# Scores ahead of the second attention, and a longer end of ScalarE's turn, in the head-group loop of a fused GRU, attention and expert kernel

## The chip, the cores and the metric

One core of a Trainium2 chip runs the whole program. The metric is the device time of one execution in microseconds (us). The engines are TensorE (PE in the profile, with its weight loads as PEld), VectorE (DVE), ScalarE (ACT), GpSimd (POOL) and SyncE (SP), which issues the transfers between memories. Each engine works through its own list of instructions in order and waits on semaphores for the others.

## What is computed

The reference, cut to its core (32 sequences of 32 steps, 256 channels, 32 heads of 64; the sequences are shorter than the attention window, so every head sees plain causal attention):

```python
h  = gru(cond_2048, x)                        # 32 steps, hidden state of 256
q, k, v = h @ Wq.T, h @ Wk.T, h @ Wv.T        # 32 heads of 64
q, k = rope(q), rope(k)
a  = softmax(mask(q @ k.T / 8))               # 32 x 32 scores per sequence and head
x  = x + (a @ v) @ Wo.T + bo
y  = causal_conv1d(x, cond_2048) + b
x  = x + top2_of_8_experts(y)                 # gated feed-forward, 128 wide
```

## The kernel before

The program has five stages: the GRU (to 84 us of the profile), the start of the attention stage (84 to about 116 us), a loop over head groups (to about 272 us), the last group, and convolution and experts (from about 299 us). The change touches the attention stage only.

The 32 heads are worked in 8 groups of 4. A group's 1024 tokens are cut into two halves of 16 sequences. Products that need precision are made of three f16 matmuls (`three`, L467): each operand is split into a rounded f16 head (`..._hi`) and a tail (`..._lo`). Heads are rounded by ScalarE, tails are made by GpSimd (weights, L1420 to L1434) or VectorE (activations). The steps of a group, by the names of the code:

- TensorE `project_qk(j, half, pairs)` (L558): queries (pair 1) or keys (pair 0) of group j into PSUM, 12 matmuls of 128x512 for a pair. For half 0 it waits for the weights' tails (`qk_w_ready`) and until VectorE has added the output projection of group j-2 out of the same PSUM banks (`x2_updated`, L566).
- VectorE `rotate(j, half, pair)` (L1095): products with the sines (L1104) and cosines (L1105). SyncE `swap` (L405) moves the sine products by four transfers each to the other half of the head dimension, and GpSimd `add_products` (L1411, the add is L1417) sums both into keys or queries. The order on GpSimd is `add_products(.,1,0)`, `add_products(.,1,1)`, the weight tails, then `add_products` of half 0 of the group after.
- ScalarE `spread_k(j, half)` (L878): two copies (L883) that place the keys of two heads block-diagonally in `k_bd`.
- TensorE `score(g, half)` (L595): 64 small f32 matmuls (L604) into `ps_s`. They wait for `spread_k` and for the summed queries (`qk_rotated`).
- VectorE `softmax_front` (L1113: mask, maximum, subtract), ScalarE `exponent` (L904), VectorE `softmax_back` (L1135: sum, reciprocal, scale, transpose), ScalarE `spread_p` (L918: four copies into `p_bd`).
- TensorE `project_v` (L578) and ScalarE `take_v` (L913) make the values in four parts.
- TensorE `attend(g, half)` (L611): one small matmul on zeros (L619), then 64 small f32 matmuls (L628) into the two banks of `ps_o`. `attend(g, 1)` waits for `prob_spread` (from `spread_p(g, 1)`) and, as it writes the banks that `attend(g, 0)` wrote, for `o_split` of the first half.
- ScalarE `head_o(g, n)` (L908, the copy is L911) rounds one bank of the attention's output, n = 0, 1 for the first half and 2, 3 for the second; VectorE `tail_o(g, n)` (L1139, L1142) makes the tail and signals `o_split`.
- TensorE `project_o(g, order)` (L634), four products of six matmuls; VectorE `add_o` (L1145, L1150) adds them to `x2`.
- ScalarE `head_qk`, `head_v`, `head_w_o` (L888 to L902) round the next groups' weights as soon as the matmuls that read the old ones are done; GpSimd's tails (L1422 a multiply, L1424 a subtract, for each of four weight pieces) wait for them. SyncE `group` (L418) loads the next weights when the tails are made and issues the first half's `swap` behind the load of the output weights.

All orders are written out by hand, one `group(g)` for each engine, in a loop of six passes (`Fori(0, GROUPS - 2)`); `last_groups` follows for the last two groups. ScalarE's, TensorE's and VectorE's pass g begins where the second half of group g's attention is due. The lists of TensorE and ScalarE are printed below; VectorE's pass (L1153) is:

```python
tail_o(g, 0); tail_o(g, 1); rotate(g + 1, 1, 1); tail_o(g, 2); tail_o(g, 3)
softmax_front(g + 1, 0)
for n in range(4): add_o(g, n, HALF_FIRST)
softmax_back(g + 1, 0); rotate(g + 2, 0, 0); softmax_front(g + 1, 1); rotate(g + 2, 0, 1)
softmax_back(g + 1, 1); rotate(g + 2, 1, 0)
```

Of the kernel before, what the change touches and what calls it, by code (L numbers as in the profile page):

```python
# [109 lines left out]
def block_kernel(nc: bass.Bass, x_t, h0, w_ih, w_hh, gate_bias, w_first, w_qk, w_v, w_o, bo, tables, w_conv, conv_b, out):  # L110
    ctx = ExitStack()
    with ctx:
# [142 lines left out]
        def attended_in(g, half):  # L255

            return ps_s if isinstance(g, int) and (g, half) == (GROUPS - 1, 1) else ps_o
# [208 lines left out]
        def _(pe):  # L466
# [128 lines left out]
            def score(g, half):  # L595

                pe.wait_ge(k_spread, g * 2 + (half + 1))
                pe.wait_ge(qk_rotated, g * 4 + (2 * half + 2))
                for tile in range(TILES_H):
                    for hp in range(HP):  # L600
                        for b in range(TILE_B):
                            seq = half * BH + tile * TILE_B + b
                            at = tile * P + hp * PAIR
                            mm = pe.matmul(ps_s[STEPS * b:STEPS * (b + 1), half, at:at + PAIR],  # L604
                                           q_s[:, hp, seq, :], k_bd[:, hp, seq, :, :], start=True, stop=True,
                                           skip_group_check=True)
                mm.then_inc(scored, 1)
# [3 lines left out]
            def attend(g, half):  # L611

                pe.wait_ge(prob_spread, g * 2 + (half + 1))
                if half == 0:
                    pe.wait_ge(v_ready, g * 4 + 4)
                elif attended_in(g, half) is ps_o:
                    pe.wait_ge(o_split, g * 4 + 2)

                pe.matmul(attended_in(g, half)[0:HEAD_DIM, 0, 0:STEPS], warm[:, 0:HEAD_DIM], warm[:, 0:STEPS], start=True, stop=True,  # L619
                          skip_group_check=True)  # L620
                for hp in range(HP):
                    for tile in range(TILES_H):
                        for e in range(2):
                            head = 2 * hp + e
                            at = (hp * TILES_H + tile) * PAIR
                            for pair in range(2):
                                rows = slice(PAIR * pair, PAIR * (pair + 1))
                                mm = pe.matmul(attended_in(g, half)[HEAD_DIM * e:HEAD_DIM * (e + 1), pair, at:at + PAIR],  # L628
                                               v_s[rows, half * TILES_H + tile, head * HEAD_DIM:(head + 1) * HEAD_DIM],
                                               p_bd[rows, half, tile * PER_GROUP + head, :], start=True, stop=True,  # L630
                                               skip_group_check=True)
                mm.then_inc(attended, 2)

            def project_o(g, order):  # L634

                pe.wait_ge(o_w_ready, g + 1)
                into, more = isinstance(g, int) and g == GROUPS - 1, isinstance(g, int) and g == GROUPS - 2
                for half, m in order:
                    if m == 0:
                        pe.wait_ge(o_split, g * 4 + (2 * half + 2))  # L640
                    if half == 0 and not into:

                        pe.wait_ge(qk_products, g * 4 + (7 + m))
                    for hp in range(HP):
                        at = (WO_LAST_AT if into else WO_AT) + hp * DIM + m * P
                        mm = three(ps_qk[:, 2 * m + half, :], w_hi[:, at:at + P], w_lo[:, at:at + P],
                                   o_hi[:, hp, half * TH:(half + 1) * TH], o_lo[:, hp, half * TH:(half + 1) * TH],
                                   hp == 0 and not into, hp == HP - 1 and not more)
                    mm.then_inc(o_projected, 1)

            def group(g):

                attend(g, 1)
                score(g + 1, 0)
                project_o(g, HALF_FIRST)
                project_qk(g + 2, 0, range(1))
                score(g + 1, 1)
                project_qk(g + 2, 0, range(1, 2))
                pe.wait_ge(v_w_ready, g + 1)
                project_v(g + 1)  # L660
                project_qk(g + 2, 1, range(1))
                attend(g + 1, 0)
                project_qk(g + 2, 1, range(1, 2))

            def last_groups(g):

                attend(g, 1)
                score(g + 1, 0)
                pe.wait_ge(x2_updated, g * 4 + 4)
                project_o(g, HALF_FIRST)  # L670
                pe.wait_ge(v_w_ready, g + 1)
                project_v(g + 1, range(1))
                score(g + 1, 1)
                project_v(g + 1, range(1, 4))
                attend(g + 1, 0)
                attend(g + 1, 1)
                project_o(g + 1, CHANNELS_FIRST)
# [13 lines left out]
            with pe.Fori(0, GROUPS - 2) as g:  # L691
                group(g)
# [102 lines left out]
        def _(act):  # L795
# [82 lines left out]
            def spread_k(j, half):  # L878

                act.wait_ge(qk_rotated, j * 4 + (2 * half + 1))  # L880
                for e in range(2):
                    rows = slice(HEAD_DIM * e, HEAD_DIM * (e + 1))
                    last = nc.scalar.copy(k_bd[rows, :, half * BH:(half + 1) * BH, e, :],  # L883
                                          k_s[rows, :, half * BH:(half + 1) * BH, :])
                last.then_inc(k_spread, 1)
# [18 lines left out]
            def exponent(g, half):  # L904
                act.wait_ge(shifted, g * 2 + (half + 1))
                nc.scalar.activation(scores(half), soft[:, half, :, :], ACT.Exp).then_inc(exp_ready, 1)

            def head_o(g, n):  # L908
                act.wait_ge(attended, g * 4 + (n + 1))
                half, pair = n // 2, n % 2  # L910
                nc.scalar.copy(part_o(o_hi, half, pair), attended_part(g, half, pair)).then_inc(o_headed, 1)  # L911

            def take_v(j, pairs=range(TILES // 2)):  # L913
                for n in pairs:
                    act.wait_ge(v_projected, j * 4 + (n + 1))
                    nc.scalar.copy(v_s[:, 2 * n:2 * n + 2, :], ps_o[:, n % 2, :]).then_inc(v_ready, 1)  # L916

            def spread_p(g, half, blocks=range(TILE_B)):  # L918

                act.wait_ge(prob_turned, g * 2 + (half + 1))  # L920
                for b in blocks:
                    part = slice(STEPS * b, STEPS * (b + 1))
                    last = nc.scalar.copy(p_bd[part, half, :, STEPS * (b % 2):STEPS * (b % 2 + 1)], turned[part, half, :, :])  # L923
                if b == TILE_B - 1:
                    last.then_inc(prob_spread, 1)

            def group(g):
                head_o(g, 0)
                head_o(g, 1)
                head_qk(g + 2, 0)  # L930
                spread_k(g + 1, 0)
                head_o(g, 2)
                head_o(g, 3)
                spread_k(g + 1, 1)
                exponent(g + 1, 0)
                head_qk(g + 2, 1)
                head_v(g)
                head_w_o(g, WO_AT)
                spread_p(g + 1, 0)
                exponent(g + 1, 1)  # L940
                take_v(g + 1)
                spread_p(g + 1, 1)

            def last_groups(g):
                head_o(g, 0)
                head_o(g, 1)
                spread_k(g + 1, 0)
                head_o(g, 2)
                head_o(g, 3)
                spread_k(g + 1, 1)  # L950
                head_v(g)
                head_w_o(g, WO_LAST_AT)
                exponent(g + 1, 0)
                spread_p(g + 1, 0, range(1))
                take_v(g + 1, range(1))
                spread_p(g + 1, 0, range(1, 2))
                take_v(g + 1, range(1, 2))
                exponent(g + 1, 1)
                spread_p(g + 1, 0, range(2, TILE_B))
                take_v(g + 1, range(2, 4))  # L960
                spread_p(g + 1, 1)
                for n in range(4):
                    head_o(g + 1, n)
# [6 lines left out]
            act.wait_ge(pool_set, 1)  # L970
            spread_p(0, 0, range(2))
            take_v(0, range(3, 4))
            spread_p(0, 0, range(2, TILE_B))
            exponent(0, 1)
            spread_p(0, 1)
            with act.Fori(0, GROUPS - 2) as g:
                group(g)
# [587 lines left out]
```

## Time and profile before

| | |
|---|---|
| Median of 3 runs | 384.75 us (383.89 to 386.73) |
| The profiled execution | 384.09 us, of which its span 382.2 us |
| Busy: PE, DVE, ACT, POOL | 357.4, 306.6, 228.8, 199.0 us |
| Mean granted TensorE clock | 0.984 of full speed |

Busy times are sums over the span, and overlap of pipelined matmuls makes a busy TensorE look fuller than it is; what an edit is worth is read from the stage in which it lies. In the rows below, the first number is the start in us from the start of the span, the second the duration; a bracket gives the idle time of that engine just before and what ended it.

### The profile page before, as it was taken

The page shows a single profiled execution, that of the slowest core. Times are in us where ns is not written, and L with a number is a line of the kernel's source. Part 1 is how long each engine was busy: PE and PEld are TensorE (multiplying, and loading weights), DVE is VectorE, ACT ScalarE, POOL GpSimd, SP SyncE. Part 2 cuts the span into 40 slices and gives each one's busy share as a digit, 9 for nine tenths or more (in the row PEclk, how much of TensorE's full clock was granted, in tenths as well). Part 3 has the DMA queues.
Part 4 walks back from the last instruction along what each step waited for, and adds up shares of the span by engine and source line. Part 5 has one row for each costly group of instructions (what it writes and reads, how often), then busy time and mean ns, then how long its engine had stood idle before and what let it go on. Part 6 is the DMA issues. An engine that isn't in the chain of part 4 may idle for free.

```text
span 382.2 us, 19021 instructions
## 1 busy us (share of the span) xinstructions
PE 357.4 (94%) x8005; PEld 256.2 (67%) x8005; DVE 306.6 (80%) x716; ACT 228.8 (60%) x507; POOL 199.0 (52%) x171
## 2 busy tenths in 40 slices
PE   7899999899987999999999999999967999999995
PEld 3788888864645565764665656656546698888884
DVE  2677777779978979979799799798835887988886
ACT  4468888864568477585665774856657354444342
POOL 9345777754726757588479476788686000000000
PEclk9999999999998999999999999999988899999998
DMA  7491000017714344553642544525461200000000
GB/s 278 178 394 67 0 0 0 0 55 158 169 29 92 124 112 96 160 119 72 197 110 82 145 103 146 130 55 157 100 130 27 32 3 3 2 27 28 0 27 27
DMA packets 20742, 34.72 MB, mean 91 GB/s; under 512 B 11376, under 2 KB 12912, under 8 KB 20464
## 3 DMA queue, kind: packets, MB, share of 16 engines
q1 hardware_dynamic: 20304, 34.26, 32.5%
q8 instruction: 15, 0.25, 0.3%
q10 hardware_dynamic: 416, 0.16, 0.2%
q14 instruction: 7, 0.06, 0.0%
HBM read 15.54 MB, written 1.05 MB: 43 GB/s over the span
## 4 chain that ended last, share of the span: by engine, by line
PE 75%; DVE 9%; ACT 4%; issue 3%; DMA 3%; POOL 2%; SPq 2%; DVEq 0%; ACTq 0%; POOLq 0%
PE ps_qk L469 11%; PE ps_qk L470 10%; PE ps_qk L471 10%; PE ps_s L487 5%; PE ps_s L604 5%; PE ps_o L469 4%; PE ps_o L470 4%; PE ps_o L471 4%; PE ps_o L487 4%; PE ps_o L628 3%; PE ps_s L469 3%; PE ps_s L471 3%; PE ps_s L470 3%; PE ps_s L480 2%; SPq L410 2%
## 5 line engine op out<-in xcount | busy, mean ns | idle before, releaser
L1417 POOL TENSOR_TENSOR arena<-arena,w_gru 128x1024 f32<-128x1024 f32 x16 | 37.4, 2355 | 37.4 <-DMA w_gru<-arena 37.3
L923 ACT COPY p_bd<-turned 32x512 f32<-32x512 f32 x64 | 39.4, 615 | 18.9 <-DVE turned L1133 18.3
L469 PE MATMUL ps_qk<-hs_hi,w_lo 128*128 128x512 f16 (+2 forms) x132 | 49.0, 374 | 0.4 <-DVE hs_lo L1185 0.3
L471 PE MATMUL ps_qk<-hs_hi,w_hi 128*128 128x512 f16 (+2 forms) x132 | 48.9, 373 | 0.0
L470 PE MATMUL ps_qk<-hs_lo,w_hi 128*128 128x512 f16 (+2 forms) x132 | 48.9, 373 | 0.0
L1417 POOL TENSOR_TENSOR arena<-conv_bd,xT 128x1024 f32<-128x1024 f32 x16 | 37.8, 2362 | 17.6 <-DMA xT<-conv_bd 17.6
L883 ACT COPY k_bd<-arena 64x1024 f32<-64x1024 f32 x32 | 33.3, 1042 | 21.8 <-POOL arena L1417 21.6
L469 PE MATMUL ps_o<-w_hi,hs_lo 128*128 128x256 f16 x128 | 35.2, 275 | 3.5 <-POOL w_lo L1424 3.5
L469 PE MATMUL ps_s<-o_hi,w_lo 128*128 (+1 forms) x128 | 34.9, 273 | 0.5 <-DVE arena L1305 0.5
L470 PE MATMUL ps_o<-w_lo,hs_hi 128*128 128x256 f16 x128 | 35.2, 275 | 0.0
L471 PE MATMUL ps_o<-w_hi,hs_hi 128*128 128x256 f16 x128 | 35.2, 275 | 0.0
L471 PE MATMUL ps_s<-o_hi,w_hi 128*128 (+1 forms) x128 | 34.9, 273 | 0.0
L470 PE MATMUL ps_s<-o_lo,w_hi 128*128 (+1 forms) x128 | 34.9, 273 | 0.0
L1104 DVE TENSOR_TENSOR conv_bd<-ps_qk,tab 128x1024 f32<-128x1024 f32 x16 | 19.5, 1222 | 16.2 <-PE ps_qk L471 16.2
L916 ACT COPY v_s<-ps_o 128x512 f32<-128x512 f32 x32 | 18.6, 585 | 16.9 <-PE ps_o L471 16.6
L1394 POOL CAST hs_hi<-stateT 128x64 f32 (+1 forms) x31 | 14.7, 473 | 20.8 <-DVE stateT L1090 20.8
L1017 ACT CAST k_bd<-arena 128x256 f16<-128x256 f32 x32 | 13.0, 405 | 20.6 <-DVE arena L1305 20.6
L469 PE MATMUL ps_qk<-o_hi,w_lo 128*128 128x512 f16 x64 | 24.8, 387 | 0.2 <-DVE o_lo L1142 0.2
L470 PE MATMUL ps_qk<-o_lo,w_hi 128*128 128x512 f16 x64 | 24.8, 387 | 0.0
L471 PE MATMUL ps_qk<-o_hi,w_hi 128*128 128x512 f16 x64 | 24.4, 381 | 0.0
L469 PEld LDWEIGHTS ps_qk<-hs_hi,w_lo 128*128 128x128 f16 x132 | 12.8, 97 | 16.4 <-DVE x L1150 1.9
L471 PEld LDWEIGHTS ps_qk<-hs_hi,w_hi 128*128 128x128 f16 x132 | 12.9, 98 | 15.1
(180 smaller groups left out, 1050.4 us busy)
## 6 DMA issues: line engine op xcount, KB each, us to landing
w_gru<-arena SPq DMA_DIRECT2D x64, 128.0 KB, 2.5
xT<-conv_bd SPq DMA_DIRECT2D x64, 128.0 KB, 2.3
raw_qk<-w_qk_dram SPq DMA_DIRECT2D x6, 512.0 KB, 3.3
arena<-w_first_dram SPq DMA_DIRECT2D x1, 2520.0 KB, 10.3
arena<-w_first_dram SPq DMA_DIRECT2D x1, 2100.0 KB, 15.1
raw_v<-w_v_dram SPq DMA_DIRECT2D x7, 256.0 KB, 2.6
raw_o<-w_o_dram SPq DMA_DIRECT2D x7, 256.0 KB, 2.8
w_gru<-w_conv_dram SPq DMA_DIRECT2D x2, 512.0 KB, 3.3
```

What stands on the lines that cost most here:

```text
L469: pe.matmul(ps, a_lo, b_hi, start=first, stop=False)
L470: pe.matmul(ps, a_hi, b_lo, start=False, stop=False)
L471: return pe.matmul(ps, a_hi, b_hi, start=False, stop=last)
L487: mm = pe.matmul(bank[BATCH * c:BATCH * (c + 1), cols], rows[:, k, :], w[:, k, c, :], start=False, stop=last and k == KC - 1, skip_group_c ...
L604: mm = pe.matmul(ps_s[STEPS * b:STEPS * (b + 1), half, at:at + PAIR], q_s[:, hp, seq, :], k_bd[:, hp, seq, :, :], start=True, stop=True, s ...
L883: last = nc.scalar.copy(k_bd[rows, :, half * BH:(half + 1) * BH, e, :], k_s[rows, :, half * BH:(half + 1) * BH, :])
L916: nc.scalar.copy(v_s[:, 2 * n:2 * n + 2, :], ps_o[:, n % 2, :]).then_inc(v_ready, 1)
L923: last = nc.scalar.copy(p_bd[part, half, :, STEPS * (b % 2):STEPS * (b % 2 + 1)], turned[part, half, :, :])
L1017: nc.scalar.copy(hid_hi[:, e % 2, :], hid_f[:, e % 2, :]).then_inc(hidden_headed, 1)
L1104: nc.vector.tensor_tensor(into[:, 1], src, over(sin, 2 * BH), ALU.mult).then_inc(qk_sines, 1)
L1394: nc.gpsimd.tensor_copy(hi, stateT[:, u, :, :]).then_inc(hs_hi_saved, 1)
L1417: nc.gpsimd.tensor_tensor(into, cosines, sines, ALU.add).then_inc(qk_rotated, 1)
```

## The change

On TensorE, `score(g + 1, 0)` is issued ahead of `attend(g, 1)` instead of behind it, in the loop and in `last_groups`. On ScalarE the first two `head_o` and `spread_k` of half 0 leave the start of a pass and stand at the end of the pass before, in the order `spread_k`, `head_o`, `head_o`, behind `spread_p(g + 1, 1)`; `head_qk(g + 2, 0)` thereby is the first of a pass. For the first pass these three stand ahead of the loop and ahead of `spread_p(0, 1)`, and there `exponent(0, 1)` moves ahead of the last two copies of `spread_p(0, 0)`. No instruction is added or taken away, and VectorE, GpSimd and SyncE keep their lists.

```diff
@@ TensorE
             def group(g):
+                score(g + 1, 0)
                 attend(g, 1)
-                score(g + 1, 0)
                 project_o(g, HALF_FIRST)
                 project_qk(g + 2, 0, range(1))
                 score(g + 1, 1)
@@
             def last_groups(g):
+                score(g + 1, 0)
                 attend(g, 1)
-                score(g + 1, 0)
                 pe.wait_ge(x2_updated, g * 4 + 4)
@@ ScalarE
             def group(g):
-                head_o(g, 0)
-                head_o(g, 1)
                 head_qk(g + 2, 0)
-                spread_k(g + 1, 0)
                 head_o(g, 2)
                 head_o(g, 3)
                 spread_k(g + 1, 1)
@@
                 take_v(g + 1)
                 spread_p(g + 1, 1)
+                spread_k(g + 2, 0)
+                head_o(g + 1, 0)
+                head_o(g + 1, 1)
 
             def last_groups(g):
-                head_o(g, 0)
-                head_o(g, 1)
-                spread_k(g + 1, 0)
                 head_o(g, 2)
                 head_o(g, 3)
@@ ScalarE, ahead of the loop
             take_v(0, range(3, 4))
+            exponent(0, 1)
             spread_p(0, 0, range(2, TILE_B))
-            exponent(0, 1)
+            spread_k(1, 0)
+            head_o(0, 0)
+            head_o(0, 1)
             spread_p(0, 1)
             with act.Fori(0, GROUPS - 2) as g:
                 group(g)
```

## Rows read from the trace of the kernel before

**Rows 1.** Windows: stretch, length, busy PE PEld DVE ACT POOL, clock, DMA, GB/s

```profile
9.00:84.00 75.00, 67.36 (x4083) 60.61 (x4073) 57.35 (x288) 55.31 (x216) 48.21 (x74) 1.00 0.22 88
...
155.00:175.00 20.00, 20.00 (x294) 12.69 (x295) 17.15 (x22) 13.38 (x22) 12.59 (x9) 1.00 0.60 157
```

**Rows 2.** Chain that ended last: the second attention of passes 1 and 5

```profile
143.83 1.09 PE ps_o L628 x64
...
246.79 1.09 PE ps_o L628 x64
```

**Rows 3.** Timeline of PE around the loop's entry

```profile
116.06 0.20 PE L619 MATMUL ps_o<-warm 128*64 128x32 f16 x1 [3.00 <-DVE o_lo L1142]
...
117.96 1.93 PE L604 MATMUL ps_s<-k_bd,arena 128*32 128x64 f32 x64 [0.60 <-ACT k_bd L883]
119.82 0.61 PE L469 MATMUL ps_qk<-o_hi,w_lo 128*128 128x512 f16 x1
...
125.46 0.38 PE L469 MATMUL ps_qk<-hs_hi,w_lo 128*128 128x512 f16 x1
```

**Rows 4.** Windows of the same entry, columns as in rows 1

```profile
117.90:119.90 2.00, 1.94 (x65) 1.78 (x66) 1.66 (x3) 1.02 (x2) 2.00 (x2) 0.50 0.79 180
```

**Rows 5.** Timeline of PE at the start of pass 2

```profile
169.06 0.38 PE L471 MATMUL ps_qk<-hs_hi,w_hi 128*128 128x512 f16 x1
...
169.50 1.16 PE L628 MATMUL ps_o<-p_bd,v_s 64*64 64x64 f32 x64
170.66 1.10 PE L604 MATMUL ps_s<-k_bd,arena 128*32 128x64 f32 x64
171.69 0.39 PE L469 MATMUL ps_qk<-o_hi,w_lo 128*128 128x512 f16 x1
```

**Rows 6.** Timeline of PEld: the first weight load of project_qk in pass 2

```profile
176.93 0.10 PEld L469 LDWEIGHTS ps_qk<-hs_hi,w_lo 128*128 128x128 f16 x1 [0.38 <-DVE x L1150]
```

**Rows 7.** Timeline of DVE in pass 2

```profile
169.47 1.23 DVE L1104 TENSOR_TENSOR conv_bd<-ps_qk,tab 128x1024 f32<-128x1024 f32 x1 [0.28 <-PE ps_qk L471]
...
171.75 1.28 DVE L1142 TENSOR_TENSOR o_lo<-ps_o,o_hi 128x512 f16<-128x512 f32 x2
```

**Rows 8.** Timeline of ACT from the end of pass 1 into pass 2

```profile
163.44 2.50 ACT L923 COPY p_bd<-turned 32x512 f32<-32x512 f32 x4
...
167.91 0.63 ACT L891 ACTIVATE w_hi<-raw_qk 128x512 f16<-128x512 f32 x1
...
170.73 1.07 ACT L911 CAST o_hi<-ps_o 128x512 f16<-128x512 f32 x2 [0.20 <-PE ps_o L628]
```

**Rows 9.** Timeline of ACT around the loop's entry

```profile
108.46 0.60 ACT L906 ACTIVATE ps_s<-soft 128x512 f32<-128x512 f32 x1
111.58 2.50 ACT L923 COPY p_bd<-turned 32x512 f32<-32x512 f32 x4 [2.52 <-DVE turned L1133]
114.10 1.07 ACT L911 CAST o_hi<-ps_o 128x512 f16<-128x512 f32 x2
115.20 0.63 ACT L891 ACTIVATE w_hi<-raw_qk 128x512 f16<-128x512 f32 x1
115.74 2.08 ACT L883 COPY k_bd<-arena 64x1024 f32<-64x1024 f32 x2
```

**Rows 10.** Timeline of DVE around the loop's entry

```profile
106.66 0.69 DVE L1119 TENSOR_TENSOR soft<-ps_s,stats 128x512 f32<-128x512 f32 x1
...
114.72 1.29 DVE L1142 TENSOR_TENSOR o_lo<-ps_o,o_hi 128x512 f16<-128x512 f32 x2 [0.93 <-ACT o_hi L911]
```

**Rows 11.** Timeline of POOL: before the entry, and in pass 2

```profile
107.22 2.35 POOL L1417 TENSOR_TENSOR arena<-arena,w_gru 128x1024 f32<-128x1024 f32 x1 [1.69 <-DMA w_gru<-arena]
...
171.16 2.36 POOL L1417 TENSOR_TENSOR arena<-conv_bd,xT 128x1024 f32<-128x1024 f32 x1 [0.25 <-DMA xT<-conv_bd]
...
189.07 4.67 POOL L1417 TENSOR_TENSOR arena<-arena,w_gru 128x1024 f32<-128x1024 f32 x2 [5.06 <-DMA w_gru<-arena]
```

**Rows 12.** Timeline of PE: project_v of the last group

```profile
283.43 0.28 PE L469 MATMUL ps_o<-w_hi,hs_lo 128*128 128x256 f16 x1 [3.49 <-POOL w_lo L1424]
```

## The prediction

> **What bounds the kernel now.** I read the windows first, then the chain that ended last, then the timelines of the loop's entry and of one pass. In the loop TensorE is busy for all 20.00 us of a window at full clock [rows 1]; the second attentions of passes 1 and 5 stand 102.96 us apart, four passes of 25.74 us [rows 2]. Matmuls are pipelined, so busy time alone proves little; better evidence is that the only late release in a pass is a weight load that waits 0.38 us for VectorE's `add_o`, and even this lies under the matmuls before it [rows 6]. So in a pass TensorE's own list sets the time, and only little can be won there. At the loop's entry it is otherwise: TensorE waits 3.00 us for the output tails, then 0.60 us for the keys, and the scores behind take 1.93 us at a granted clock of 0.50, that is 1.2 GHz [rows 3, 4], where a pass takes 1.10 us [rows 5]. `project_o` there lasts 5.64 us (119.82 to 125.46) [rows 3], in a pass 5.24 us (171.69 to 176.93) [rows 5, 6]. Idle 3.6 us and some 1.2 us of half clock are all that the change can win.
>
> **The entry.** No instruction is added, no transfer is moved, and SyncE's and GpSimd's lists stay; what changes is who stands ahead of whom on ScalarE and TensorE. `exponent(0, 1)` can start when VectorE's subtract ends, at 107.35 [rows 10], 1.1 us before its 108.46 [rows 9]. Behind it come two copies of `spread_p(0, 0)`, half of 2.50 us [rows 9], to 109.25. `attend(0, 0)` waits for these. They ended by 108.46 before, so it is 0 to 0.8 us later; I take 0.2, as a `project_qk` stands before it on TensorE and covers most. Then `spread_k(1, 0)`, 2.08, to 111.35; two `head_o`, 1.10 with the step to the next (114.10 to 115.20), to 112.45; `spread_p(0, 1)`, 2.50, to 114.95 [rows 9]. Its probabilities were ready by 111.58 even before [rows 9].
>
> TensorE was done with `project_qk` at 113.06 (116.06 less 3.00) [rows 3], now 113.3. `score(1, 0)` has its keys at 111.4 and its queries at 109.6 (107.22 + 2.35) [rows 11], so it runs at once and takes 1.03 (170.66 to 171.69) [rows 5], to 114.3. The tails for `attend(0, 1)`: VectorE had idled 0.93 before 114.72 [rows 10], so it was free at 113.79, now at 112.7 because of the earlier exponent; with 1.29 for the pair they are done at 114.0. The last release is `spread_p(0, 1)` at 114.95: attention from 115.15, `project_o` from 116.25 instead of 119.82. With pauses of 0.7 in place of 3.0 and 0.6 I take the clock to stay up.
>
> **A pass.** Before, `attend(g, 1)` began 0.44 after the last `project_qk` matmul, `score(g + 1, 0)` behind it [rows 5]. Exchanged, the two take the same time in sum, so `project_o` starts as before, but the attention begins and ends 1.03 later. The first rounding of the second half started at 170.73, having waited 0.20 for this attention [rows 8]; now 171.76. Its tail follows 0.62 behind (114.10 to 114.72) [rows 9, 10], at 172.38; before it started at 171.75, being held up by the rotation in front of it on VectorE [rows 7]. So 0.63 of the 1.03 are not covered. Behind the tails VectorE does `softmax_front` and three `add_o` without a pause, 5.18 us until `project_qk(g + 2, 0)` may load weights (171.75 to 176.93) [rows 6, 7], and this load was late already by the 0.38 that the matmuls just cover. So TensorE stands for 0.63 in every pass. Bounds: 0 if VectorE had other slack, 1.03 if nothing covers. I take 0.63, as each end of it is a row. From the start of the attention to that load it is now 0.63 + 176.93 - 170.53, some 7.04 us.
>
> Applied to pass 0: 115.15 + 7.04 = 122.2 against 125.46, a gain of 3.27.
>
> **What queues behind the moved `spread_k`.** It waits for GpSimd's `add_products(g + 2, 0, 0)`. Behind it on ScalarE are now `head_o` twice and the next `head_qk`; VectorE's tails, and through them `attend(g, 1)`, wait for the first, GpSimd's weight tails for the second. In pass 2 the spreads end at 165.94, the copies of keys at 168.05, so the first tails end 0.62 + 1.29 later, at 169.96 [rows 8 to 10]. The attention needs them at 170.4: covered by 0.4. But the next rotation started at 169.47 [rows 7] and now has to wait until 169.9 or so, 0.45 later; in the loop this is just covered (it still ends before the tails of the second half), in the last group not: there TensorE waits 3.49 for GpSimd's tails of the value weights [rows 12], behind the sums that come of this rotation. Cost there 0.45; bounds 0 and 1.03.
>
> Pass 1 pays once more. GpSimd does not share in the entry's gain: `head_qk(2, 0)` moves from 115.20 [rows 9] to 115.0 only, and from `head_qk` to the next group's first sum it is 21.16 us (167.91 to 189.07) [rows 8, 11], giving 136.15. Sum 2.36, keys 2.08, then 0.62 and 1.29: first tails at 142.5. TensorE, 3.27 ahead, would start that attention at 143.83 - 3.27 + 1.03 = 141.6 [rows 2]; it starts about 142.7, and `project_qk` at 149.75 against 151.19 (176.93 - 25.74). Of 3.27, 1.45 is left. If GpSimd is quicker by that one microsecond, 2.6 is left.
>
> **Sum.** -1.45, then four passes at +0.63, 2.5, and +0.45 in the last group: +1.5 us. The profiled execution was 384.09, of which the span 382.2 and 1.9 around it; it would become 385.6. The median lies 0.66 above the profiled one, so I predict 386.3.
>
> **Rivals.**
>
> *The ring through ScalarE and GpSimd becomes the bound (slower).* Before, `head_qk` stood ahead of `spread_k` and beside the roundings. Now keys, two roundings, `head_qk`, weight tails, the load, the swaps and the next first sum form a closed ring: 21.16 + 2.36 + 2.08 + 1.10 = 26.70, or 26.45 without the 0.25 that GpSimd waited for a transfer [rows 8, 9, 11]. A pass by my reckoning is 26.37. The ring decides as soon as the real one is longer than that; some waits in the 21.16 may close up, which speaks against it, later transfers speak for it. At 26.70 over five passes: +1.65, 387.9; transfers 0.3 slower add 1.5 more, 389.4, over 1% slower.
>
> *The clock falls in every pass (slower).* The Trainium skill (TensorE: Matmul & The Clock Gate, "HAM oscillation — how this bites in real kernels") warns that a pause which comes again in each turn of a loop makes each turn start at the low clock. In this kernel the clock stayed 1.00 from 9 to 84 us with 7.6 of 75 us idle in many small pauses [rows 1], and fell after 3.6 us of pauses in 5 [rows 3, 4]. If it fell in each of six passes at the entry's price of 1.2: 393.5.
>
> *The clock falls at the entry all the same.* +1.2: 387.5.
>
> *TensorE has slack in a pass (faster).* The Trainium skill (Perfetto Trace Analysis, "Identifying the Most-Contended Engine") calls matmul busy time a bad measure of what is left and points to the busy time of weight loads. By rows 1 that is 12.69 of 20.00. With slack, the 0.63 would vanish, and pass 1's 1.0 with it: -3.27 + 0.45, 381.9. Against it speaks the load that already came late [rows 6].
>
> *It does not do what it says.* Should `score(1, 0)` still wait behind ScalarE's new order, entry and loop both give nothing: 384.8.
>
> **How the numbers follow.** Forecast 0.52; ring 0.20; clock in each pass 0.05; clock at the entry 0.08; slack 0.10; nothing 0.05. A measurement of this kernel can tell some 1% from no change, 3.85 us: faster means under 380.9, slower over 388.6. Under 380.9 only a part of the slack case: 0.04. Over 388.6 the clock in each pass, nearly half of the ring, and the forecast's upper tail: 0.18. Within: 0.78. The likeliest case has its own range of 384.9 to 387.7; the whole range reaches to most of the slack case and the longer ring, 382.4 to 389.8.
>
> **What the profile after would show.** Right: the 3.00 and 0.60 pauses at the entry gone, one of 0.7 or so ended by ScalarE's `p_bd`; clock 1.00 there; passes of 26.3 to 26.5 us, with TensorE waiting about 0.6 for `add_o` (L1150) in each; in pass 1 a wait for tails (L1142); the wait for GpSimd's value weights near 4 us. Wrong: passes of 25.74; or waits of `score` or `attend` for GpSimd's sums and the tails in all passes (the ring); or a clock under 1.00 inside the loop.

## The result, and the profile after

The changed kernel took 388.51 us (median of 20 runs, 386.31 to 390.10) beside 385.07 us of the kernel before (20 runs on the same chip). The ratio is 1.0077 with a 95% interval of 1.0058 to 1.0096: 3.0 us slower, 2.2 to 3.7. The forecast was 386.3 us (range 382.4 to 389.8), 1.5 us slower. The profiled execution of the changed kernel took 388.82 us, of which its span 386.8 (before: 384.09 and 382.2), at the same mean clock of 0.984. The trace of e10 below is of a slow execution, so only its passes, which ran at a clock of 1.00, are read from it.

4.6 us between the spans are more than the ratio says. The two traces stand 1.37 us apart before any changed instruction has run: `score(0, 1)` starts at 104.03 in the one and at 105.40 in the other. The edits come later in the program than this, and the offset belongs to the single execution: in the other traces of this study the same instruction starts between 104.34 and 106.45, at 105.28, 105.36 and 105.51 in the three that are the kernel before up to this point (e5, e2, e12). It is taken off below. From then on:

| TensorE starts | before | after | difference less 1.37 | step | forecast |
|---|---|---|---|---|---|
| `project_qk(2, 0)`, pass 0 | 125.46 | 123.67 | -3.16 | -3.16 | -3.27 |
| `project_qk(3, 0)`, pass 1 | 151.19 | 151.19 | -1.37 | +1.79 | +1.82 |
| `project_qk(7, 0)`, pass 5 | 254.16 | 256.90 | +1.37 | +2.74 | +2.5 |
| `project_v(7)`, last group | 283.43 | 286.86 | +2.06 | +0.69 | +0.45 |
| `score(7, 1)`, last group | 285.00 | 289.53 | +3.16 | +1.10 | 0 |
| end of the span | 382.2 | 386.8 | +3.2 | 0 | 0 |

The first four steps came within 0.25 us of the forecast; the fifth was not in it. The median of 388.51 lies inside the whole range and outside the 384.9 to 387.7 that the prediction gave its likeliest case. The timeline of TensorE in the changed kernel, around the entry and at the places where it waits for another engine (line numbers are one higher than before from L926 on):

```profile
116.50 0.20 PE L619 MATMUL ps_o<-warm 128*64 128x32 f16 x1 [0.80 <-ACT p_bd L923]
...
123.67 0.39 PE L469 MATMUL ps_qk<-hs_hi,w_lo 128*128 128x512 f16 x1 [0.60 <-DVE x L1151]
...
143.88 0.20 PE L619 MATMUL ps_o<-warm 128*64 128x32 f16 x1 [0.66 <-DVE o_lo L1143]
...
151.19 0.39 PE L469 MATMUL ps_qk<-hs_hi,w_lo 128*128 128x512 f16 x1 [0.73 <-DVE x L1151]
...
256.90 0.39 PE L469 MATMUL ps_qk<-hs_hi,w_lo 128*128 128x512 f16 x1 [0.60 <-DVE x L1151]
...
286.86 0.40 PE L469 MATMUL ps_o<-w_hi,hs_lo 128*128 128x256 f16 x1 [4.08 <-POOL w_lo L1425]
```

At the entry the pauses of 3.00 and 0.60 [rows 3] are gone; 0.80 and 0.60 are left. Every pass now has a wait of 0.60 to 0.73 for `add_o` (L1151), where before 0.38 lay under the matmuls [rows 6]. Pass 1 has a second wait, 0.66 for the tails. The wait of the last group grew from 3.49 [rows 12] to 4.08.

By this timeline alone the chain that the prediction named is the cause: the later attention, its roundings, their tails, `add_o`. The chain of work that ended last (start, duration, what; its pieces of 1 us and more), followed through one pass of the changed kernel, shows another:

```profile
163.86 2.37 POOL arena L1418
167.31 1.04 ACT k_bd L883
168.37 1.07 ACT o_hi L911 x2
170.18 1.04 POOL raw_qk L1423
172.42 2.36 POOL arena L1418
178.26 1.04 POOL raw_qk L1423
179.38 1.16 POOL w_lo L1425
181.62 1.16 POOL w_lo L1425
183.93 6.39 issue
190.35 2.36 POOL arena L1418
```

It runs through GpSimd's first sum, the keys, the two roundings, GpSimd's weight tails, a stretch of 6.39 us called "issue", and the next first sum, and it does so from the sums at 119.33 to the first sum at 243.04; in pass 5 it goes over to `add_o`. This is the ring that the prediction gave 0.20. The stretch is SyncE's queue (SPq), here one pass later:

```profile
209.43 0.33 SPq L398 DMA_DIRECT2D raw_v<-w_v_dram  x1
211.52 0.33 SPq L398 DMA_DIRECT2D raw_o<-w_o_dram  x1
211.99 4.99 SPq L410 DMA_DIRECT2D w_gru<-arena  x8
```

VectorE makes the sine products for the first four of these eight swaps from 207.03 to 208.25; SyncE holds them back until 211.99, as it must load the output weights first and that load waits for GpSimd's tails of them. From 190.35 to 216.60, the next first sum, it is 26.25 us. So the chain through `add_o` and the ring both lie at 26.4 us a pass, and the trace of this kernel can't tell which of them decides. The experiments can.

The windows of the last group in the changed kernel (stretch, length, busy PE PEld DVE ACT POOL, clock, DMA, GB/s) belong to the step that was not in the forecast:

```profile
283.00:285.00 2.00, 0.00 (x0) 0.00 (x0) 1.81 (x4) 0.05 (x1) 1.92 (x2) 1.00 0.98 183
285.00:287.00 2.00, 0.14 (x1) 0.13 (x2) 0.54 (x1) 0.62 (x1) 1.92 (x3) 0.69 0.81 121
287.00:289.00 2.00, 2.00 (x11) 1.40 (x10) 0.00 (x0) 0.00 (x0) 1.92 (x3) 0.50 0.05 7
289.00:291.00 2.00, 2.00 (x59) 1.59 (x61) 0.00 (x0) 1.20 (x2) 2.00 (x2) 0.50 0.00 0
```

TensorE stands idle for 4.08 us, the granted clock falls to 0.50, that is 1.2 GHz, before the wait is over, and all of `project_v(7)`'s first part and the scores behind it run at half clock: 286.86 to 289.53 are 2.67 us where the kernel before took 1.57 (283.43 to 285.00).

### The profile page after: what moved, and what is told of

Read it like the earlier page. It is cut to its first block, busy times and chain, and to the rows that moved or that the text cites. A ratio compares the mean times of both kernels' runs of the same rounds, so it can differ in the third digit from the quotient of the medians.

```text
span 386.8 us, 19015 instructions
## 1 busy us (share of the span) xinstructions
PE 358.8 (93%) x8005; PEld 256.0 (66%) x8005; DVE 306.4 (79%) x716; ACT 229.4 (59%) x507; POOL 199.1 (51%) x171
## 4 chain that ended last, share of the span: by engine, by line
PE 40%; issue 18%; POOL 17%; DVE 11%; ACT 11%; DMA 1%; SPq 1%; DVEq 0%; ACTq 0%; POOLq 0%
POOL arena L1418 8%; PE ps_s L487 5%; PE ps_o L487 4%; POOL w_lo L1425 4%; ACT k_bd L883 3%; PE ps_s L469 3%; PE ps_s L471 3%; PE ps_s L470 3%; PE ps_qk L469 3%; POOL raw_qk L1423 3%; PE ps_qk L471 3%; PE ps_qk L470 3%; PE ps_o L469 2%; PE ps_s L480 2%; PE ps_o L470 2%
## 5 line engine op out<-in xcount | busy, mean ns | idle before, releaser
L1143 DVE TENSOR_TENSOR o_lo<-ps_o,o_hi 128x512 f16<-128x512 f32 x30 | 19.3, 683 | 10.9 <-ACT o_hi L911 10.8
L1395 POOL CAST hs_hi<-stateT 128x64 f32 (+1 forms) x31 | 14.7, 473 | 21.5 <-DVE stateT L1091 21.5
```

Source lines behind the costliest of these rows:

```text
L1143: nc.vector.tensor_tensor(part_o(o_lo, half, pair), attended_part(g, half, pair), part_o(o_hi, half, pair), ALU.subtract)\
L1395: nc.gpsimd.tensor_copy(hi, stateT[:, u, :, :]).then_inc(hs_hi_saved, 1)
```

## The experiments

Ratios are to the kernel before, run on the same chip, with 95% intervals; microseconds are worked out with its 385. Period means from one pass to the next in the profiled execution.

**e1: TensorE's order undone.**

```diff
 # in group and in last_groups of the changed kernel
-                score(g + 1, 0)
                 attend(g, 1)
+                score(g + 1, 0)
```

> The changed kernel, but TensorE does the second attention ahead of the next scores again, in the loop and in the last groups; ScalarE's new order stays. Two theories of the passes' 26.4 us. Chain theory (the forecast: the later attention delays the roundings, the tails and so add_o): with the attention back in its place passes are 25.74, the four passes that gave back 2.75 give back nothing, and the kernel is about 0.5 to 1 us under the kernel before. Ring theory (GpSimd's first sum, the keys spread, the roundings that now stand behind them, VectorE's list, the swap of halves and the next first sum close a ring of their own): passes stay at 26.3 to 26.4, TensorE now waits some 0.7 us in each for tails (o_split) in place of add_o, and the time stays within 0.5 us of the changed kernel, some 3 us over the kernel before.

Measured: 388.51 us, 1.0080 (1.0052 to 1.0109), 3.1 us slower; periods 26.53, 26.44, 26.44 and 26.30. The attention in pass 3 and 5:

```profile
197.04 0.20 PE L619 MATMUL ps_o<-warm 128*64 128x32 f16 x1 [0.75 <-DVE o_lo L1143]
...
249.78 0.20 PE L619 MATMUL ps_o<-warm 128*64 128x32 f16 x1 [0.62 <-DVE o_lo L1143]
```

The waits for `add_o` are gone and waits for the tails stand in their place. This is what the ring theory said: ScalarE's new order alone holds the passes at 26.3 to 26.5. The chain through `add_o` can't be the only cause. The gain and loss lie elsewhere than in the changed kernel, though: less its offset of 1.13, `project_qk(2, 0)` comes only 1.36 earlier than before, in place of 3.16, and pass 1 then takes 26.29 in place of 27.52.

**e2: ScalarE's order undone.** The kernel before with TensorE's two exchanges and nothing else.

> The kernel before, with TensorE's exchange alone (scores ahead of the second attention); ScalarE's loop and prologue as before, with the roundings and the weights' heads ahead of the keys. Chain theory: the scores wait for keys spread late, some 1.2 us in every pass, and add_o comes 0.6 to 0.8 late on top: passes of some 27.5, the entry about 2 us later than before: 8 to 12 us slower than the kernel before. If the exchange cost nothing by itself (TensorE has slack), passes stay under 26.2 and the kernel is within 3 us of the kernel before.

Measured: 397.71 us, 1.0322 (1.0262 to 1.0382), 12.4 us slower, 10.1 to 14.7, where 8 to 12 were expected; periods of 27.67. Two rows of one pass:

```profile
176.32 1.10 PE L604 MATMUL ps_s<-k_bd,arena 128*32 128x64 f32 x64 [1.22 <-ACT k_bd L883]
...
184.52 0.39 PE L469 MATMUL ps_qk<-hs_hi,w_lo 128*128 128x512 f16 x1 [0.60 <-DVE x L1150]
```

Here the roundings are early, so no tail can be late through ScalarE's list, and TensorE still waits 0.60 for `add_o` in each of passes 1 to 5, where `project_o` follows the second attention at once. So the chain is a limit of its own as well, near the 0.63 that the prediction had worked out.

**e3: the new order in pass 0 alone.** Pass 0 is written out ahead of the loop.

```diff
 # TensorE, kernel before
-            with pe.Fori(0, GROUPS - 2) as g:
+            with pe.Fori(0, 1) as g:
+                group(g, True)                # score(1, 0), then attend(0, 1)
+            with pe.Fori(1, GROUPS - 2) as g:
                 group(g)
 # ScalarE, ahead of its loop; its pass 0 then leaves these three out
-            spread_p(0, 0, range(2, TILE_B))
             exponent(0, 1)
+            spread_p(0, 0, range(2, TILE_B))
+            spread_k(1, 0)
+            head_o(0, 0)
+            head_o(0, 1)
             spread_p(0, 1)
```

> Pass 0 is written out ahead of the loop with the changed order (exponent early, keys spread and first roundings ahead of the loop, scores ahead of the attention); passes 1 to 5 and the last groups have the order of before. If the forecast's split into a gain at the entry and a loss in the passes is right, the gain of 3.2 us stays and passes are 25.74: 2.5 to 3.3 us faster than the kernel before. If the gain is only borrowed (GpSimd, which has no share in it, holds pass 1 back in any order), pass 1 gives 1.8 of it back and 1.0 to 1.5 us are left.

Measured: 382.93 us, 0.9932 (0.9902 to 0.9963), 2.6 us faster. Its trace stood 0.35 behind that of before at `score(0, 1)`; `project_qk(2, 0)` starts at 122.67, so 3.14 are gained; the next two passes take 25.83 and 25.90 and the others 25.74. Of the entry's gain 0.25 is given back. So GpSimd's lag costs pass 1 its 1.8 us only where the roundings stand behind the keys, and the gain at the entry is real.

**e4: TensorE kept busy in the wait of the last group** of the changed kernel.

```diff
                 project_o(g, HALF_FIRST)
+                keep_clock(16, ps_s[:, 1, :])     # 16 matmuls of 128x512 on zeros
                 pe.wait_ge(v_w_ready, g + 1)
```

> The changed kernel with 16 products of 128x512 without use in TensorE's wait for the value weights of the last group, so that it does not stand idle there for 4 us. If the 1.1 us that the tail lost beyond the longer wait are the clock that fell in that wait, the values' projection behind it runs at full clock from its start and the kernel is 1 to 2.5 us faster than the changed kernel, so within 2 us of the kernel before. If they are something else (the scores wait for keys there), nothing changes: 3 us over the kernel before.

Measured: 385.82 us, 1.0007 (0.9982 to 1.0033). Against the changed kernel's 1.0077 that is 2.7 us less, give or take 1.2. The timeline:

```profile
281.14 3.62 PE L525 MATMUL ps_s<-warm 128*128 128x512 f16 x16
285.58 0.28 PE L469 MATMUL ps_o<-w_hi,hs_lo 128*128 128x256 f16 x1 [0.82 <-POOL w_lo L1426]
...
286.99 1.10 PE L604 MATMUL ps_s<-k_bd,arena 128*32 128x64 f32 x64
```

From the start of `project_v(7)` to that of the scores it is now 1.41 us in place of 2.67, and the scores take 1.10 in place of 1.93: 2.1 us of this stage were the clock, and the 1.10 of the table are a part of them (the kernel before lost the scores' share as well). The products without use show that the 1.10 are the clock and not a later release.

**e5: the same at the entry of the kernel before**, 12 products in the wait of 3.00 us [rows 3].

> The kernel before, with 12 products of 128x512 without use in TensorE's wait of 3.00 us for the first tails ahead of the loop; no order is changed. They keep TensorE busy there, but the tails and the keys come no earlier. If the 1.2 us of half clock at the entry are a part of the gain by themselves, scores there take 1.10 in place of 1.93 and the kernel is 0.9 to 1.4 us faster than the kernel before; the other 2 us of the entry's 3.2 are then the new order's. If the pace there was set by the keys and tails alone, no difference is seen.

Measured: 383.45 us, 0.9943 (0.9911 to 0.9974), 2.2 us faster, 1.0 to 3.4; 0.9 to 1.4 were expected. In the trace the second attention and the scores of pass 0 come at 117.31 and 119.20, 1.25 and 1.24 later than before, as all did from `score(0, 1)` on (105.28 to 104.03); the scores take 1.10, and the next attention (139.66 to 139.70) is 0.04 earlier. So 1.29 of the entry's 3.16 are clock, which is within what was expected, and 1.9 are idle time. Its span is 0.7 shorter and started 1.25 later, 1.95 in all; the other 0.7 lies at the end, where the last attention happened to run at full clock in this execution (1.16 in place of 1.99), which the edit does not touch.

**e9: the swaps ahead of the load**, in the changed kernel.

```diff
 # SyncE, group
+                swap(g + 2, 0, 0)
                 sp.wait_ge(o_w_ready, g + 2)
                 load(raw_o, w_o, g + 1, o_loaded)
-                swap(g + 2, 0, 0)
                 swap(g + 2, 0, 1)
```

> The changed kernel, but SyncE issues the four swaps of the next group's first sine products ahead of the load of the output weights, for which it waits until GpSimd has split those weights. This shortens the ring (GpSimd's splits, SyncE's queue, swap, first sum, keys, roundings, heads) by about 2 us and leaves the order of TensorE, VectorE and ScalarE alone. If the ring alone sets the pace, passes fall back to 25.74 and the kernel is 2 to 3 us under the kernel before. If the chain by add_o is a limit of its own at nearly the same length (the forecast's 26.37), passes stay at 26.3 to 26.4 with a wait of 0.6 us for add_o in each, and the time stays within 1 us of the changed kernel, 2 to 3 us over the kernel before.

Measured: 385.80 us, 1.0026 (0.9993 to 1.0059), 2.0 us less than the changed kernel, give or take 1.5. The chain theory had expected a time within 1 us of the changed kernel and had not counted pass 1. Pass 1 takes 26.49 in place of 27.52; the four passes behind it are all 26.38:

```profile
177.59 0.39 PE L469 MATMUL ps_qk<-hs_hi,w_lo 128*128 128x512 f16 x1 [0.59 <-DVE x L1151]
...
203.97 0.39 PE L469 MATMUL ps_qk<-hs_hi,w_lo 128*128 128x512 f16 x1 [0.59 <-DVE x L1151]
```

Its chain of waits has left GpSimd and runs as the prediction drew it:

```profile
169.46 1.03 PE ps_s L604 x64
170.62 1.14 PE ps_o L628 x64
171.78 0.59 ACT o_hi L911
172.45 0.45 issue
173.00 0.68 DVE o_lo L1143
173.69 0.62 DVE ps_s L1116
174.32 0.70 DVE stats L1118
175.09 0.57 issue
175.66 1.89 DVE x L1151 x3
177.59 0.39 PE ps_qk L469
```

Without the ring the chain alone gives 26.38. The ring's own part in the changed kernel was 1.03 in pass 1 and 0.2 in the other four.

**e10: e1 and e9 together.**

> Both edits: TensorE's order of before (as in e1) and the swaps ahead of the load (as in e9), with ScalarE's new order. If two limits of nearly one length hold the passes at 26.4, each alone enough, this is the first kernel with that order of ScalarE that has passes of 25.74; it keeps the gain at the entry and is 2 to 3 us under the kernel before. If passes stay over 26.2, there is a third limit that neither theory names.

Measured: 387.26 us, 1.0038 (1.0008 to 1.0068); passes of 26.30 at a clock of 1.00 (the profiled execution took 390.33 us). Neither theory is enough here: chain and ring are out of the way, and TensorE still waits 0.62 for the tails in each pass. The chain of waits names a third limit:

```profile
190.51 0.50 ACT v_s L916
191.01 0.60 ACT p_bd L923
...
192.87 0.62 ACT p_bd L923
193.51 0.89 ACT k_bd L883
194.81 0.83 issue
195.64 0.59 ACT o_hi L911
196.31 0.45 issue
196.89 0.67 DVE o_lo L1143
197.81 1.09 PE ps_o L628 x64
```

It is ScalarE's own list. From the last copy of values, which follows TensorE's `project_v` at once, it works without a pause through the probabilities, the keys and the first roundings, and the tail behind them starts 6.4 us later, at 196.89. TensorE was ready for the attention at 196.98 (197.60 less 0.62), before that tail was done.

**e11: the roundings ahead of the keys**, in e10.

```diff
-                spread_k(g + 2, 0)
                 head_o(g + 1, 0)
                 head_o(g + 1, 1)
+                spread_k(g + 2, 0)
```

> As e10 (TensorE's order of before, swaps ahead of the load), but ScalarE's turn ends with the two roundings and then the keys, not the other way round. In e10 TensorE still waited 0.61 us for tails in each pass, and ScalarE had no pause between the last copy of values and the roundings: its own list, with 2.10 us of keys ahead of the roundings, would be the limit. If so, that wait vanishes and passes come down to 25.74 (or to at most 26.2, if GpSimd, whose heads are still behind the keys, now delivers the second weight tails late); 1.5 to 3 us faster than e10. If the wait stays, the limit is something else.

Measured: 385.35 us, 1.0021 (0.9988 to 1.0054); passes of 26.25, a little over the 26.2 that were the upper end. The wait for tails is gone, which confirms ScalarE's list as the limit in e10. In its place stands one of 0.43 to 0.45 that the expectation had named as possible:

```profile
206.24 0.39 PE L469 MATMUL ps_qk<-hs_hi,w_lo 128*128 128x512 f16 x1 [0.44 <-POOL w_lo L1425]
```

The heads of the weights still stand behind the keys, and here the weight tails that GpSimd makes of them are what comes last. The gain over e10 that was expected, 1.5 to 3 us, did not come; by the ratios it is 0.7, which their intervals can't tell from nothing.

**e6, e7 and e12: what a better kernel keeps.** All three have products without use in three waits behind the loop (14 ahead of `project_v(7)`, 5 ahead of each of the last two attentions). e6 adds them to e3, e12 to the kernel before, and e7 to the kernel before with ScalarE's prologue and pass 0 of e3 but TensorE's order untouched.

> Pass 0 with the changed order and the others as before (as in e3), and products without use in TensorE's three waits behind the loop: 14 while it waits for the value weights, 5 ahead of each of the last two attentions. The first scores and projections behind the waits take 4.0 us at half clock in e3, and would take 2.4 at full clock: 1.6 us off e3's time, 3.5 to 4.5 us under the kernel before. If the waits' ends, not the clock, set the time behind them, it equals e3.

Measured: 380.04 us, 0.9870 (0.9826 to 0.9914), 5.0 us faster, 3.3 to 6.7, where 3.5 to 4.5 were expected; span of the profiled execution 377.3, mean clock 0.999.

> As e6, but TensorE's order is that of before everywhere; only ScalarE's list ahead of the loop and in pass 0 is changed. By rows, the exchange at the entry then covers 1.03 us of the wait for the probabilities but ends 1.03 closer to add_o: the attention waits 1.8 in place of 0.7, add_o's 0.7 goes, and the time is within 0.5 us of e6 (3.5 to 5 us under the kernel before). If the exchange carries the gain at the entry, 1 us or more of it is lost against e6.

Measured: 381.34 us, 0.9892 (0.9859 to 0.9925), 4.2 us faster. Its attention waits 1.85 for the probabilities and nothing for `add_o`, as worked out. The difference to e6 is 0.8 us, give or take 2.1, so the times leave open what the exchange on TensorE adds at the entry. The traces say more. Behind its wait of 1.85 us e7 shows a clock of 0.50 from 118 to 120 us and slow scores:

```profile
118.44 1.93 PE L604 MATMUL ps_s<-k_bd,arena 128*32 128x64 f32 x64
```

e11 has the same order and the same wait at the entry, but there the clock stayed at 1.00:

```profile
117.56 1.10 PE L604 MATMUL ps_s<-k_bd,arena 128*32 128x64 f32 x64
```

Less its offset to the trace of before, `project_qk(2, 0)` comes 1.35 earlier than before in e7, 2.87 in e11 and 3.15 in e6. So ScalarE's order brings most of the gain as long as the clock stays up, and the exchange adds 0.3; where the clock falls behind the longer wait, as in e1 and e7, the exchange adds 1.8. How often it falls there in other executions these traces do not show.

> The kernel before, with the products without use in TensorE's three waits behind the loop (as in e6) and nothing else. The kernel before spent 1.94 us on the scores and 1.6 more than at full clock in this part: if that is the clock alone, 1.5 to 2.2 us faster than the kernel before, and the rest of e6's gain is the entry's.

Measured: 383.61 us, 0.9963 (0.9941 to 0.9986), 1.4 us faster, just under the 1.5 to 2.2 expected; its interval, 0.5 to 2.3, holds them. With three waits filled in place of e4's one, that is less than the 2.7 of e4, but a difference of 1.3 with an uncertainty of 1.5 is only a hint that the clock cost the kernel before less at the end than the changed one; in the profiled executions the difference was the 1.10 of the table.

**e13: the changed order with both repairs**, e9's swaps and the products without use.

> The changed order everywhere, with the swaps ahead of the load (as in e9) and products without use in the three waits behind the loop (16, 5 and 5). If the account is complete, the changed kernel's 3.0 us over the kernel before lose the 1.2 that e9's passes saved in the trace and the 2.7 that e4 saved: 0.5 to 1.5 us under the kernel before, with passes of 26.38, 0.63 of them for add_o. The five passes of 26.38 in place of 25.74 then keep it 3 us or more over the kernel e6. If the two savings are not independent, it stays within 0.5 us of the kernel before or over it.

Measured: 384.33 us, 0.9978 (0.9949 to 1.0006), 0.8 us faster where the interval still holds no change, with passes of 26.38 and 0.60 for `add_o` in each. The account agrees with this: 3.0 less 1.2 (the passes of e9 in its trace) less 2.7 (e4) is -0.9. The 2.7 alone is uncertain by 1.2, and e4 filled one wait where this kernel fills three, so the agreement is no closer than that. With its loop repaired as far as the study found, the changed order only draws level with the kernel before; e6, with the loop of before, is 4.2 us under it by the two ratios.

## Why the prediction came out as it did

**The entry: right.** It said -3.27 and got -3.16, by its own steps. Less the 1.37, the exponent ran at 107.38 (forecast 107.35), `spread_k(1, 0)` at 109.28 (109.25), `spread_p(0, 1)` at 112.50 (112.45) and the attention at 115.13 (115.15). The clock stayed up, as taken; e5 shows that 1.29 of the gain are clock. ScalarE's order carries it: with TensorE's exchange alone (e2) `project_qk(2, 0)` came 2.4 later than before. The exchange keeps the wait in front of the attention short (0.80 here, 1.85 in e1 and e7).

**A pass: the term was right, the account of it incomplete.** 0.63 was forecast, 0.69 came. "0.63 of the 1.03 are not covered" is confirmed by e2, where TensorE waits 0.60 for `add_o`, and by e9, whose passes are 0.64 longer than before. The step "covered by 0.4" for what queues behind the moved `spread_k` held in the changed kernel, where no attention of passes 2 to 5 waits for the tails. It held only because the attention comes 1.03 later; e1 and e10 show that ScalarE's new order costs 0.6 to 0.7 with the attention in its old place. So the two halves of the change hide each other. ScalarE's alone costs a pass 0.56 to 0.7 (e10, e1), TensorE's alone 1.93, of it 1.22 for late keys and 0.60 for `add_o` (e2), and both together 0.69. Undoing either one gains nothing, which the sum of the prediction does not show.

**Pass 1: right.** The first sum came at 136.04 (forecast 136.15), the attention at 142.51 (142.7), and 1.79 was given back (1.82). Of its 1.82 the prediction gave 1.1 to the lag of GpSimd's first sum (142.7 less 141.6) and the rest to the chain. e9 took 1.03 away by SyncE's queue alone and kept 0.75, so the two sizes were right. What can be moved of the lag is not GpSimd's work but the swaps' place behind the load, inside the prediction's stretch of 21.16 us.

**The ring: a rival that was partly true.** Its length was given as 26.45 to 26.70, and the changed kernel's first sums stand 26.45, 26.49, 26.25 and 26.44 apart. It decides in passes 2 and 3, by about 0.1 over the chain (26.46 and 26.49 against the 26.38 of e9), and in pass 1. The chance split a question between two cases that were not exclusive.

**The last group: mis-sized and one step missing.** From `project_qk(7, 0)` to `project_v(7)` it became 0.69 longer, not 0.45. The rows bear out the mechanism and give the size. VectorE's rotation behind the first tails and GpSimd's sum of it, before:

```profile
272.44 1.23 DVE L1104 TENSOR_TENSOR conv_bd<-ps_qk,tab 128x1024 f32<-128x1024 f32 x1 [0.28 <-PE ps_qk L471]
...
278.67 2.35 POOL L1417 TENSOR_TENSOR arena<-conv_bd,xT 128x1024 f32<-128x1024 f32 x1 [2.17 <-DMA xT<-conv_bd]
```

and after:

```profile
276.00 1.21 DVE L1105 TENSOR_TENSOR conv_bd<-ps_qk,tab 128x1024 f32<-128x1024 f32 x1
...
282.12 2.34 POOL L1418 TENSOR_TENSOR arena<-conv_bd,xT 128x1024 f32<-128x1024 f32 x1 [2.86 <-ACT w_hi L896]
```

The rotation ahead of these tails moved by 2.75 (268.60 to 271.35), this one by 3.56, so 0.81 more, and its sum by 3.45, 0.70 more. It is the rotation that was sized too small, and the swaps between are no slower (5.0 us from its end to the sum before, 4.9 after). The prediction then let the work behind this wait run as before. It did not: the wait of 4.08 us brought the clock down, 1.10 us more, as e4 shows. The prediction weighed the clock at the entry and in each pass, and not at the one place where its own sum made an idle time of 3.49 us longer.

**The clock in every pass and the slack: neither rival came.** From 151 to 257 us the changed kernel's windows show a clock of 1.00 with 103.24 of 106.00 us busy; four pauses of 0.60 to 0.71 and the end of a fifth lie in this stretch:

```profile
151.00:257.00 106.00, 103.24 (x1513) 62.32 (x1514) 90.80 (x122) 68.31 (x106) 72.63 (x49) 1.00 0.46 119
```

The Trainium skill (TensorE: Matmul & The Clock Gate, "HAM oscillation — how this bites in real kernels") tells of turns of a loop that each start at the low clock behind a pause; here the pauses of 0.7 us did not bring it down, and the waits of 3.00 and 4.08 us and the 1.85 of e1 and e7 did. Weight loads were busy for only 62.32 of those 106 us, and yet there was no slack: the 0.60 of `add_o` is paid in full in each pass of e9.

Forecast and result differ by 2.2 us in the medians and 1.5 by the ratio. By the table it is 1.7: 0.11 from the entry, 0.24 from the passes, 0.24 from the last group and 1.10 from its clock, which is thus the step that the prediction missed.

## What to carry to other kernels

When two lists are reordered together, time each half alone: two edits can each cost the same microsecond and hide each other, so that undoing one looks useless. A gain that lies at a loop's entry should be taken by writing out the first pass, not by giving every pass the order that suits the first. Look at every wait of the last engine in the path that a change makes longer, also at the far end of the program: here TensorE's clock came down with waits of 1.85 to 4.08 us, and matmuls without use in those of 3.00 (e5) and 4.08 us (e4) paid for themselves.

## What the runs showed of the hardware that was not expected

- Mean granted clock and time differ from one execution of a kernel to the next. The changed kernel's 20 runs have clocks of 0.983 to 0.996, and its fastest (386.31 us) is one of the two at 0.996. e6, whose TensorE has no long pause behind the loop, stays at 0.995 to 1.000 in its six runs, from 378.74 to 382.00 us. The Trainium skill (TensorE: Matmul & The Clock Gate, "Part 1: The HAM clock gate (the "warmup" mystery)") says of a kernel's start that the number of matmuls at the low clock varies from run to run; that agrees with the start here, where 15 products for warming up took 4.10 us in the trace of before and 4.68 in that after.
- One wait can bring the clock down in one execution and not in another: behind the same wait of 1.85 us the scores took 1.93 us in e1 and e7 and 1.10 in e11.
- The clock can fall in a wait or only behind it, and costs unlike amounts: with the wait at 3.49 us (to 283.43) the windows of before still show 1.00 from 282 to 284 and 0.65 from 284 to 286, the part of `project_v(7)` ahead of the scores took 1.57 us and the scores 1.94; with 4.08 us it was down before the end, and they took 2.67 and 1.93.
- Eight swaps of 128 KB kept SyncE's queue busy for 4.99 us, 0.62 each, and stood 3.74 us behind their first data, as a load ahead of them waited for GpSimd; with four of them ahead of that load pass 1 was 1.03 us shorter (e9).
